# Two-expert tiles of a mixture-of-experts kernel taken in pairs, stage by stage

**Profiler page.** How to read it: one execution, slowest core, us unless ns; L and a number is a source line. 1 busy time by engine, 2 the same in 40 slices (tenths; PEclk the granted TensorE clock), 3 DMA queues, 4 the chain that set the end, 5 groups by cost and what they waited for, 6 DMA issues and landing times.

```text
span 202.7 us, 3989 instructions
## 1 busy us (share of the span) xinstructions
PE 162.6 (80%) x1247; PEld 105.7 (52%) x1247; DVE 108.3 (53%) x406; ACT 77.9 (38%) x232; POOL 99.3 (49%) x111
## 2 busy tenths in 40 slices
PE   0990269899988999999999999699969799978300
PEld 0470158745735677776666666466534286436200
DVE  2999982187585354457676544344401630585451
ACT  2647488315611344445565545355621200210000
POOL 7593211002057775456665566450005777677740
PEclk9999999999967699999999999999999999999955
DMA  5899999997012354335599999973231333245442
GB/s 137 253 377 379 373 375 392 392 389 287 4 39 84 88 152 120 87 107 162 174 300 317 338 347 344 343 241 105 88 124 51 107 99 95 91 125 145 125 125 78
DMA packets 28532, 40.31 MB, mean 199 GB/s; under 512 B 3720, under 2 KB 26265, under 8 KB 28384
## 3 DMA queue, kind: packets, MB, share of 16 engines
q1 hardware_dynamic: 24576, 31.66, 45.2%
q0 software_dynamic: 3936, 8.40, 14.9%
HBM read 33.76 MB, written 8.65 MB: 209 GB/s over the span
## 4 chain that ended last, share of the span: by engine, by line
PE 48%; DVE 12%; DMA 10%; SPq 10%; issue 7%; ACT 6%; POOL 4%; POOLq 1%; DVEq 0%; ACTq 0%
PE pb L909 13%; PE pb L1016 9%; PE pb L993 6%; PE pb L1037 6%; SPq L288 6%; DMA y_slots<-ysb 5%; PE pb L968 4%; PE pb L1063 4%; POOL z L416 3%; DMA xs<-in_x 2%; DVE sc L567 2%; PE pb L1001 2%; ACT ysb L525 2%; SPq L301 2%; DMA xg<-z_rows,tok 1%
## 5 line engine op out<-in xcount | busy, mean ns | idle before, releaser
L386 POOL DMA_INDIRECT xg<-z_rows,tok x32 | 32.3, 1009 | 27.1 <-issue 12.0
L416 POOL DMA_INDIRECT z<-y_slots,slot_i x32 | 32.2, 1007 | 26.8 <-DMA y_slots<-ysb 16.7
L1016 PE MATMUL pb<-w_sb,xgT 128*64 128x128 f32 x400 | 34.3, 294 | 0.0
L909 PE MATMUL pb<-zT,shared_sb 128*128 128x512 f32 x64 | 32.0, 655 | 0.7 <-ACT ysb L525 0.7
L809 DVE TENSOR_TENSOR hh<-sg,pb 128x128 f32<-128x128 f32 x50 | 14.4, 288 | 28.6 <-ACT sg L519 26.9
L802 DVE COPY xgT<-pb 128x256 f32<-128x256 f32 x50 | 21.1, 423 | 12.4 <-PE pb L993 12.2
L993 PE MATMUL pb<-ident,xg 128*128 128x128 f32 x100 | 25.9, 343 | 1.9 <-DMA xg<-z_rows,tok 1.5
L1016 PEld LDWEIGHTS pb<-w_sb,xgT 128*64 128x64 f32 x400 | 21.7, 141 | 8.7 <-issue 8.5
L525 ACT ACTIVATE ysb<-pb 128x256 f32<-128x256 f32 x50 | 19.2, 383 | 16.4 <-PE pb L1037 10.6
L1037 PE MATMUL pb<-w_sb,hT 64*64 64x128 f32 x400 | 22.7, 298 | 3.0 <-ACT ysb L525 3.0
L404 POOL DMA_INDIRECT xg<-z_rows,tok_now x18 | 18.0, 998 | 12.3 <-issue 7.2
(11 more groups left out here) (153 smaller groups left out, 194.2 us busy)
## 6 DMA issues: line engine op xcount, KB each, us to landing
w_sb<-in_weights SPq DMA_DIRECT2D x8, 1536.0 KB, 13.4
w_sb<-in_weights SPq DMA_DIRECT2D x36, 192.0 KB, 4.3
y_slots<-ysb SPq DMA_DIRECT2D x25, 256.0 KB
shared_sb<-in_shared SPq DMA_DIRECT2D x1, 1536.0 KB, 9.3
xs<-in_x SPq DMA_DIRECT2D x4, 256.0 KB, 4.3
z_rows<-z SPq DMA_DIRECT2D x4, 256.0 KB, 11.1
out<-xs SPq DMA_DIRECT2D x8, 128.0 KB, 1.8
xg<-z_rows,tok POOLq DMA_INDIRECT x32
```

The lines of the kernel that those rows point to most:

```text
L386: g.indirect_dma_start(xg[:, n, :], None, z_dram, bass.IndirectOffsetOnAxis(ap=tok[:, t:t + 1], axis=0), bounds_check=N - 1, oob_is_err=Fa ...
L416: g.indirect_dma_start(z[:, j % NC, :].bitcast(I32), None, y_dram, bass.IndirectOffsetOnAxis(ap=slot_i[:, 0, j:j + 1].bitcast(U32), axis=0 ...
L909: ins = t.matmul(pb[2 * (n % 2) + g][:, :], sgu_sb[:, i, g, h, hc * P:(hc + 1) * P], zT[:, h, blk * 512:(blk + 1) * 512], start=(h == 0), ...
L1016: ins = t.matmul(pb[2 + n][h, 0:2 * F], xgT[:, n, c, h], w_sb[:, 2 * tile.slot + g, c * 2 * F:(c + 1) * 2 * F], start=(c == 0), stop=(c == ...
```

**Starting point.**

| what | us |
|---|---|
| median of 3 runs (lowest, highest) | 206.31 (203.95, 207.03) |
| the profiled execution, its own time | 204.47 |
| its span in the trace | 202.7 |
| first gather on GpSimd / first transpose of x on TensorE | 57.33 / 60.46 |
| last gather issued on GpSimd | 135.6 |
| shared units begin on TensorE after the last tile | 150.30 |
| first gather back of y on GpSimd | 153.34 |

**Task.**

```python
z = _layernorm(x1)                                   # x1 = x + attention(_layernorm(x), ctx)
logits = flat @ Wr.T + 0.5 * dom                     # flat: z as 1024 rows, E = 64
scores = softmax(logits)
_, topk_idx = top_k(logits + router_bias, 4)
# topk_scores: scores of the chosen, normalised; combine: the same, scattered to [1024, 64]
g = einsum('nd,edf->enf', flat, Wg)                  # F = 64
u = einsum('nd,edf->enf', flat, Wu)
h = silu(g) * u
out = einsum('enf,efd->nd', h * combine.T[:, :, None], Wd)
for i in range(2):                                   # shared experts, hidden width 256
    out = out + (silu(flat @ Sg[i]) * (flat @ Su[i])) @ Sd[i]
return x1 + out
```

**Patch.** All steps take two tiles at a time: TensorE transposes the x of both, then the hh of both, then does gate/up of both, then down of both; ScalarE copies hT of both with one instruction and y of both with one. The copies of transposed x get six buffers instead of two. The stores of y are issued from ScalarE's queue, each right behind the copy of y. SyncE then only issues the reloads of weights, one tile's worth at a time as more down steps have finished; they begin with slot 6 instead of slot 14, and spread over about 30 tiles.

```diff
--- before.py
+++ after.py
@@ -56,7 +56,11 @@
 EARLY = 2
 NR = NJ // GJ
 LG_BANK = (4, 6)
-LEAD = NP - U
+SLOT0 = 6
+def over_slot(j):
+    return SLOT0 + j if j < U - 4 else NP - U + j
 @dataclass
@@ -73,7 +77,15 @@
 def turn_tile(turn, j):
-    return Tile(turn * U + (NP + j), turn * (U // XB) + (NP + j) // XB, (NP + j) % XB, NP + j - U if j >= 0 else NP + j, j)
+    return Tile(turn * U + (NP + j), turn * (U // XB) + (NP + j) // XB, (NP + j) % XB, over_slot(j) if j >= 0 else NP + j, j)
+def static_pair(p):
+    return static_tile(2 * p), static_tile(2 * p + 1)
+def turn_pair(turn, k):
+    return turn_tile(turn, 2 * k), turn_tile(turn, 2 * k + 1)
 def build_xattn_moe(nc, x, proj, amask, kmask, router, task, b2, rbias, shared, weights, out):
@@ -117,7 +129,7 @@
         kneg = z[:, 0:B, :].rearrange("p b t -> p (b t)")
         aneg = z[:, B:B + TPB, :]
         xg = sb("xg", [P, XB, D])
-        xgT = sb("xgT", [P, 2, DC, P])
+        xgT = sb("xgT", [P, XB, DC, P])
         sg = sb("sg", [P, 2, F])
         hh = sb("hh", [P, 2, 2, F])
         hT = sb("hT", [P, 2, P])
@@ -237,17 +249,17 @@
         block = ctx.enter_context(nc.Block())
-        def tiles(eng, step, lags):
-            for s in range(NP):
-                step(lambda lag: static_tile(s - lag) if s >= lag else None, s, None)
+        def rounds(eng, step, lags):
+            for p in range(NP // 2):
+                step(lambda lag: static_pair(p - lag) if p >= lag else (), p, None)
             n_turns = turn_count(eng)
             with eng.Fori(0, n_turns) as turn:
-                for k in range(U):
-                    step(lambda lag: turn_tile(turn, k - lag), k, turn)
+                for k in range(U // 2):
+                    step(lambda lag: turn_pair(turn, k - lag), k, turn)
             for k in range(lags - 1):
-                step(lambda lag: turn_tile(n_turns, k - lag) if k < lag else None, None, n_turns)
+                step(lambda lag: turn_pair(n_turns, k - lag) if k < lag else (), None, n_turns)
             return n_turns
         @block.sync
@@ -283,37 +295,21 @@
                     skip_runtime_bounds_check_because="VectorE has bounded the expert of every group by E - 1")
                 return list(experts)
-            def load_over(experts, j):
+            def load_over(turn, experts, j):
+                first, after = over_slot(0) + 1 + j * 7 // 4, NP + j + 1
+                sp.wait_ge(y_ps, turn * (after - first) + first)
                 for g, e in enumerate(experts):
-                    sp.dma_start(w_sb[:, 2 * (LEAD + j) + g, :],
+                    sp.dma_start(w_sb[:, 2 * over_slot(j) + g, :],
                                  weights[bass.ds(e, 1), :, :].rearrange("o p n -> p (o n)")).then_inc(ld_over[j], 16)
-            def store_two(q):
-                n = q % YB
-                sp.wait_ge(y_sb, q + 2)
-                sp.dma_start(y_dram[q * P:(q + 2) * P, :].rearrange("(u p) d -> p u d", p=P),
-                             ysb[:, n:n + 2, :].bitcast(I32)).then_inc(y_out[n // 2], 16)
-            def store_two_of(turn, k):
-                n = (LEAD + k) % YB
-                sp.wait_ge(y_sb, turn * U + (LEAD + k + 2))
-                sp.dma_start(y_dram[bass.ds((turn * U + (LEAD + k)) * P, 2 * P), :].rearrange("(u p) d -> p u d", p=P),
-                             ysb[:, n:n + 2, :].bitcast(I32)).then_inc(y_out[n // 2], 16)
-            for q in range(0, LEAD, 2):
-                store_two(q)
             sp.wait_ge(expert_ok, 2)
             n_turns = turn_count(sp)
             with sp.Fori(0, n_turns) as turn:
                 for k in range(0, U, 2):
-                    store_two_of(turn, k)
                     experts = experts_of(turn * (2 * U) + 2 * k)
-                    load_over(experts[:2], k)
-                    load_over(experts[2:], k + 1)
-            for k in range(0, U, 2):
-                store_two_of(n_turns, k)
+                    load_over(turn, experts[:2], k)
+                    load_over(turn, experts[2:], k + 1)
             for i in range(NT):
                 sp.wait_ge(mixed, (i + 1) * K)
@@ -506,25 +502,30 @@
             for n in range(1, EARLY):
                 unit(n)
-            def step(which, s, turn):
-                tile = which(3)
-                if tile:
-                    act.wait_ge(hT_ps, tile.at + 1)
-                    a.activation(hT[:, tile.col % 2, :], pb[7][:, 0:P], ACT.Identity).then_inc(hT_sb, 1)
-                tile = which(1)
-                if tile:
+            def step(which, p, turn):
+                if which(2):
+                    first = which(2)[0]
+                    act.wait_ge(hT_ps, first.at + 2)
+                    a.activation(hT[:, :, :], pb[7][:, 0:2 * P].rearrange("p (n l) -> p n l", n=2), ACT.Identity).then_inc(hT_sb, 2)
+                for tile in which(1):
                     n = tile.col % 2
                     act.wait_ge(gu_ps, tile.at + 1)
                     a.activation(sg[:, n, :], pb[2 + n][:, 0:F], ACT.Silu).then_inc(silu_ok, 1)
-                tile = which(4)
-                if tile:
-                    act.wait_ge(y_ps, tile.at + 1)
-                    if turn is not None or tile.at >= YB:
-                        act.wait_ge(y_out[tile.col // 2], tile.uses * 16)
-                    a.activation(ysb[:, tile.col, :].rearrange("p (c d) -> p c d", c=2), pairs[2][:, :, 0:P], ACT.Identity).then_inc(y_sb, 1)
-            tiles(act, step, 5)
+                if which(2):
+                    first = which(2)[0]
+                    act.wait_ge(y_ps, first.at + 2)
+                    if turn is not None or first.at >= YB:
+                        act.wait_ge(y_out[first.col // 2], first.uses * 16)
+                    a.activation(ysb[:, first.col:first.col + 2, :].rearrange("p n (c d) -> p c n d", c=2),
+                                 pairs[2][:, :, 0:2 * P].rearrange("p c (n d) -> p c n d", n=2), ACT.Identity).then_inc(y_sb, 2)
+                    rows = (y_dram[first.at * P:(first.at + 2) * P, :] if turn is None else
+                            y_dram[bass.ds(turn * (U * P) + (NP + first.j) * P, 2 * P), :])
+                    act.wait_ge(y_sb, first.at + 2)
+                    act.dma_start(rows.rearrange("(u p) d -> p u d", p=P),
+                                  ysb[:, first.col:first.col + 2, :].bitcast(I32)).then_inc(y_out[first.col // 2], 16)
+            rounds(act, step, 3)
             for n in range(EARLY, len(units)):
                 unit(n)
@@ -793,46 +794,41 @@
             for n in range(EARLY):
                 unit(n)
-            def step(which, s, turn):
-                tile = which(0)
-                if tile:
-                    n = tile.col % 2
+            def step(which, p, turn):
+                for tile in which(0):
                     dve.wait_ge(xT_ps, tile.at + 1)
-                    v.tensor_copy(xgT[:, n, :, :], pb[n][:, 0:D].rearrange("p (c n) -> p c n", c=DC)).then_inc(xT_sb, 1)
-                tile = which(1)
-                if tile:
+                    v.tensor_copy(xgT[:, tile.col, :, :],
+                                  pb[tile.col % 2][:, 0:D].rearrange("p (c n) -> p c n", c=DC)).then_inc(xT_sb, 1)
+                for tile in which(1):
                     n = tile.col % 2
                     dve.wait_ge(silu_ok, tile.at + 1)
-                    if turn is not None or tile.at >= 2:
-                        dve.wait_ge(hT_ps, tile.at - 1)
                     v.tensor_tensor(hh[:, n, :, :], sg[:, n, :].unsqueeze(1).broadcast_to([P, 2, F]),
                                     pb[2 + n][:, F:2 * F].unsqueeze(1).broadcast_to([P, 2, F]), ALU.mult).then_inc(h_ok, 1)
                 if turn is not None:
-                    if s == U - 1:
+                    if p == U // 2 - 1:
                         v.tensor_copy(tok_now[:, :], tok_over[:, bass.ds(turn * U + U, U)]).then_inc(tok_set, 1)
                     return
...
+                if 7 <= p < 15:
+                    for j in range(4 * (p - 7), 4 * (p - 6)):
+                        pick_choice(j)
+                if p == 15:
                     weights_of_choices()
-            tiles(dve, step, 2)
+            rounds(dve, step, 2)
             def add_choice(j):
@@ -984,23 +980,23 @@
             pe.wait_ge(unit_sb, 2)
-            def step(which, s, turn):
-                tile = which(0)
-                if tile:
+            def step(which, p, turn):
+                for tile in which(0):
                     pe.wait_ge(got[tile.col], (tile.uses + 1) * 16)
                     for h in range(DC):
+                        if h == 0 and tile.col % 2 == 0 and (turn is not None or p):
+                            pe.wait_ge(xT_sb, tile.at)
+                        if h == 1 and turn is not None:
+                            pe.wait_ge(ld_over[tile.j], turn * 32 + 32)
                         ins = t.transpose(pb[tile.col % 2][:, h * P:(h + 1) * P], xg[:, tile.col, h::DC], ident[:, :])
```

(60 more changed lines are left out.)

**Effect.** New time over old: 0.9642, so faster.

The kernel after takes 197.3 us (median of 10 runs, 195.97 to 198.76); the kernel before, timed beside it, 205.73 us (203.32 to 207.11). The medians lie 8.4 us apart, where 10.8 were forecast; the ratio is 0.9642, with a 95% interval of 0.9586 to 0.9698.

The account below looks back on a forecast made before the run. The prediction took TensorE to bound the expert stage. From 206.3 us it took off 12.8 for shape changes and 2 for stores and reloads, and gave back 4: about 195.5 us, 189 to 202 in 8 of 10.

Parts of the forecast that it names:

- 0.255 us less per tile, 12.8 us: TensorE, expert stage: three 0.17 us shape changes once per pair of tiles save 0.255 us per tile, 12.8 over 50.
- Stores off that queue and paced reloads: Expert stage: most of the down matmuls' 3.0 us wait for ScalarE's copy of y goes; counted as 2 us.
- As an estimate I give back 4 us: Expert stage: 4 us of the savings don't arrive, for gathers, ScalarE's stores, VectorE's picks and bandwidth.
- the gathers that can't follow: GpSimd, expert stage: gather plus issue keeps tiles from passing below about 1.3 us for long; TensorE alone would reach 1.25.
- what VectorE gave back: Expert stage: VectorE, with four picks per pair, is close to the round for eight pairs; part of the 4 us.
- What follows the stage only moves forward with it: Behind the expert stage: shared units on TensorE and gathers back on GpSimd only move forward; no gain or loss added.
- The way to the slower side: Expert stage: stores take 10 us, ScalarE stops some 2.5 us in about ten rounds, near 216 us; slower by over 2%: 0.07.

**Why the gain came, and where the prediction was off.**

The main cause of the gain, 8.4 us by the medians and 7.3 by the ratio: TensorE changes its operand shape half as often. A tile has three such changes, transposes (128 by 128) to gate/up (128 by 64) to down (64 by 64) and back, and at each of them the weight loads stop for 0.17 us. With two tiles per step a tile took 1.26 us instead of 1.51. When only the order on TensorE was changed so that a pair had five changes instead of three, and every other part of the change was kept, the round of two tiles went from 2.52 to 2.86 us and the ratio to the kernel before from 0.9642 to 0.9959. The Trainium skill, "TensorEngine Tiling (Array Packing)", section Tiling Modes, says that changing the tiling mode drains TensorE. The trace agrees in that there is a gap of 0.17 us at each change and none between two steps of one shape.

Point by point, against the prediction:

- "0.255 us less per tile, 12.8 us", by half as many changes of shape: right per tile. Measured 3.02 / 2 - 2.52 / 2 = 0.25 us in the steady stretch, which would be 12.5 us if all 50 tiles had it.
- "Stores off that queue and paced reloads", 2 us: true within the stage, not in the time. With stores and reloads put back as they were and the pairs kept, the stage ended 2.8 us later and TensorE waited 4.4 us for copies of hT, but the kernel took 197.86 us against 197.3, a difference within the noise: TensorE waited less at the end of the stage and kept its full clock behind it. By the rows of the kernel after, moving the store into ScalarE's stream put its issue, 0.38 us, into the chain of the last two pairs; that this alone took back what the move had saved was not shown.
- "As an estimate I give back 4 us" within the stage, with the gathers that can't follow named first: of the 14.8 us forecast ahead of that, the stage gained 9.45 in the trace, so 5.35 went, and mostly not to the gathers. Between the transposes of the 7th and of the 49th tile the gain is 10.9 us (59.99 instead of 70.93). Nothing was gained up to the 7th tile (10.64 us against 10.47), where the first gate/up step now comes only behind the fourth gather, and the time from the 49th tile to the end of the stage grew from 8.44 to 9.76 us, where the last pairs wait for ScalarE. The limit named was there, gathers every 1.30 us where TensorE took one every 1.26, but behind the first four tiles it cost one wait of 0.72 us, for a gather that took 5.91 us to land. One wait of 1.07 us that the trace puts to "issue" wasn't taken apart, nor what VectorE gave back.
- "What follows the stage only moves forward with it": this step failed. The part behind the stage, the shared units on TensorE and the gathers of y back on GpSimd, got longer by 2.4 us, 52.4 to 54.8. TensorE, waiting for ScalarE at the end of the stage for 0.59, 1.53 and 1.04 us, was granted half its clock from about 139.5 to 146 us, and the first 24 matmuls of the shared units took 12.88 us instead of 10.54. With useless transposes in these waits the clock stayed up, the matmuls took 10.54 us, the part behind the stage 52.4 us, and the kernel 194.97 us. Of the 10.8 us forecast the traces show 6.4; of the missing 4.4 this term is 2.4, the stage 1.35 and the part ahead of the stage 0.65. On this the Trainium skill, "TensorE: Matmul & The Clock Gate", Part 1, states: "the default state is throttled, and activity releases the throttle." The trace agrees on both edges: 0.50 after the idle stretches, 1.00 again by 148 us, with the matmuls back to back from 141.50.
- The way to the slower side, stores that take 10 us and stop ScalarE, didn't come: in the kernel after ScalarE waited for no store, where it had waited 5.8 us for them before.
- That the number came so near is in part luck. The sum started from 206.3 us, the median of three executions; the ratio puts the kernel before at 204.6, and from there the same terms give 193.8 us, 3.5 below the 197.3 measured.

**What to carry to other kernels.**

When the matmul row of TensorE has no gap, look at the weight loads: a gap that repeats where the operand shape changes is a price per change, and grouping steps of one shape is worth up to that price times the changes saved (here 12.5 us, of which the stage kept 9.45). Then look at what the faster stage leaves behind it: where a pipeline runs empty, every instruction in the chain of the last pair counts, a DMA issue of 0.38 us too, and idle time there can cost more through the clock of the next stage than by itself (here 2.3 us by the clock, for 3.2 us of idle time instead of 2.0). A part of a change that gains in its stage can lose the same in the next one, and only a run with that part undone shows it.

**What the hardware showed that was not expected.**

- Idle waits of 0.59 and 1.53 us, with TensorE busy about half of 136 to 140 us, were followed by the lower clock; waits of 0.77 and 1.06 us at the same place, with the stores put back, were not, nor were the four of the kernel before (0.31 to 0.70 us).
- A gather of 128 rows took 5.91 us to land while weights were being reloaded, longer than the store of 5.77 us that held up the kernel before.
